# Attention's end reordered: square from PSUM, norms in two banks, roots ahead of squares, the second norm in halves, fillers moved

## The edit

On ScalarE the square of a block is taken straight from PSUM with the bias in the activation, before the biased copy; the inverse root of a block stands ahead of the next block's square and reads its norm from PSUM. The clamp on VectorE goes: Ln gets a tiny bias, and the root is bounded by a minimum in the residual's first operation, while the gain moves to the second. The norms alternate between two banks. GpSimd scales seven of the eight query tiles, VectorE the last. The second layer norm, its transposes and its split are done in two halves of 256 columns; the silu table is loaded after the copies. The late key products move from step 0 to step 1, two filler matmuls (FILL) are added at step 4, and WARM goes from 5 to 4.

```diff
--- before.py
+++ after.py
@@ -38,9 +38,11 @@
 LAG, GATED_LAG, OUT_LAG, OUT_FIRST = 3, 2, 3, 20
 HALVED = range(1, DUOS - 3)
 GATED, GATES = 4, 3
-WARM = 5
+FILL, WARM = 2, 4
+X2_HALVES = [slice(0, 256), slice(256, 512)]
 LN_EPS, RMS_EPS = 1e-5, 1e-6
 NORM_SCALE = 2.0 ** 20
+RN_MOST, TINY = 1e12 / 2.0 ** 10, 1e-30
 EXP_TOP = 80.0
 LOG_EXP = "natural_log_exp_and_others"
 
...
@@ -173,6 +175,7 @@
         r3, y3 = sb("r3", [P, H]), sb("y3", [P, H])
 
         q_ps = [bank[0], bank[1], bank[4]]
+        x2t_ps, norm_ps = [prep_ps, att_ps[0]], [prep_ps, q_ps[2]]
 
 
         names = (["xt", "cw", "cb", "bdt", "dsk", "a", "wx", "wdt", "wk", "wv", "wo", "wq", "bo", "gain", "us", "wout",
...
@@ -313,6 +316,7 @@
             pool.memset(blocks[:, :], 0.0)
             pool.memset(wo_sb[:, :, :], 0.0)
             pool.memset(eps_ln[:, :], LN_EPS)
+            pool.memset(tiny[:, :], TINY)
             pool.memset(eps_rms[:, :], RMS_EPS).then_inc(const_step, 1)
             pool.wait_ge(const_step, 1)
             pool.affine_select(out=ident[:, :], in_=ident[:, :], compare_op=ALU.not_equal, fill=1.0, base=0,
@@ -412,7 +416,7 @@
             pool.wait_ge(att_full, len(ATT))
             load_ffn("dw", dw, down_w)
 
-            for t in range(TILES):
+            for t in range(TILES - 1):
 
                 pool.wait_ge(qr_done, t + 1)
                 if t >= 2:
@@ -588,14 +592,13 @@
                 to = slice(c * P, (c + 1) * P)
                 if c == 0:
                     need(act, "bo")
+                act.activation(usq[:, to], att_ps[c % 2][:, 0:P], ACT.Square, bias=bo_sb[:, :]).then_inc(usq_done, 1)
                 act.activation(u2[:, to], att_ps[c % 2][:, 0:P], ACT.Identity, bias=bo_sb[:, :]).then_inc(u2_done, 1)
-                act.wait_ge(u2_done, c + 1)
-                act.activation(usq[:, to], u2[:, to], ACT.Square).then_inc(usq_done, 1)
 
             def inverse_norm(c):
                 to = slice(c * P, (c + 1) * P)
-                act.wait_ge(bound_done, c + 1)
-                act.activation(rn[:, to], rn[:, to], ACT.Ln, scale=NORM_SCALE).then_inc(norm_log, 1)
+                act.wait_ge(norm_full, c + 1)
+                act.activation(rn[:, to], norm_ps[c % 2][:, to], ACT.Ln, bias=tiny[:, :], scale=NORM_SCALE).then_inc(norm_log, 1)
                 act.wait_ge(norm_log, c + 1)
                 act.activation(rn[:, to], rn[:, to], ACT.Exp, scale=-0.5).then_inc(norm_root, 1)
 
@@ -617,16 +620,16 @@
                     exp_queries(t)
                 if 1 <= t <= 2:
                     late_mat(t - 1)
+                if t >= 8 and t % BC == 0:
+                    inverse_norm((t - 8) // BC)
                 if 6 <= t < TILES + 6 and t % BC == 0:
                     attention_out((t - 6) // BC)
-                if t >= 9 and t % BC == 1:
-                    inverse_norm((t - 9) // BC)
-            inverse_norm(KC - 1)
             inverse_root(rstd[:, :], mv[:, 1:2], eps_ln[:, :], 1)
+            for h, some in enumerate(X2_HALVES):
+                act.wait_ge(x2t_full, h + 1)
+                act.activation(x2t_hi[:, 2 * h:2 * h + 2, :], x2t_ps[h][:, some].rearrange("p (c t) -> p c t", c=2),
+                               ACT.Copy).then_inc(x2t_hi_done, 1)
             act.preload_act_table_set("silu_and_others")
-            act.wait_ge(x2t_full, 1)
-            act.activation(x2t_hi[:, :, :], prep_ps[:, :].rearrange("p (c t) -> p c t", c=KC),
-                           ACT.Copy).then_inc(x2t_hi_done, 1)
 
             def ffn_silu(n):
                 w = FGROUPS[n][1]
@@ -859,18 +862,24 @@
                     dve.wait_ge(q_norm, t - 1)
                 dve.reciprocal(qr[:, t % 2, :], qz[:, t % 2, :]).then_inc(qr_done, 1)
 
-            def bound_norm(c):
-                dve.wait_ge(norm_full, c + 1)
-                dve.tensor_scalar(rn[:, c * P:(c + 1) * P], prep_ps[:, c * P:(c + 1) * P], 1e-24, None,
-                                  ALU.max).then_inc(bound_done, 1)
+            def last_queries():
+                t = TILES - 1
+                dve.wait_ge(qr_done, TILES)
+                dve.wait_ge(eq_t_full, t - 1)
+                dve.tensor_tensor(
+                    eq[:, t % 2, :].rearrange("p (h d) -> p h d", h=HEADS),
+                    xq[:, t % QRING, :].rearrange("p (h d) -> p h d", h=HEADS),
+                    qr[:, t % 2, :].unsqueeze(2).to_broadcast([P, HEADS, DH]), ALU.mult).then_inc(q_last, 1)
 
             def residual_x2(c):
                 to = slice(c * P, (c + 1) * P)
                 dve.wait_ge(norm_root, c + 1)
-                dve.scalar_tensor_tensor(out=u2[:, to], in0=u2[:, to], scalar=g8[:, 0:1], in1=rn[:, to],
-                                         op0=ALU.mult, op1=ALU.mult).then_inc(u2_step, 1)
+                dve.wait_ge(u2_done, c + 1)
+                dve.scalar_tensor_tensor(out=u2[:, to], in0=rn[:, to], scalar=RN_MOST, in1=u2[:, to],
+                                         op0=ALU.min, op1=ALU.mult).then_inc(u2_step, 1)
                 dve.wait_ge(u2_step, c + 1)
-                dve.tensor_tensor(u2[:, to], u2[:, to], x1[:, to], ALU.add).then_inc(u2_sum, 1)
+                dve.scalar_tensor_tensor(out=u2[:, to], in0=u2[:, to], scalar=g8[:, 0:1], in1=x1[:, to],
+                                         op0=ALU.mult, op1=ALU.add).then_inc(u2_sum, 1)
                 dve.wait_ge(u2_sum, c + 1)
                 return dve.bn_stats(bn[:, c, :], u2[:, to])
 
@@ -878,27 +887,29 @@
             for t in range(TILES + 7):
                 if t < TILES:
                     query_maxima(t)
-                if t == 0:
-
-                    for c in range(2):
-                        keys("mat", BC - 1, c)
                 if 2 <= t < TILES + 2:
                     query_sums(t - 2)
                 if t < TILES:
                     subtract_maxima(t)
+                if t == 1:
+
+                    for c in range(2):
+                        keys("mat", BC - 1, c)
                 if 2 <= t < TILES + 2:
                     invert_sums(t - 2)
-                if t >= 8 and t % BC == 0:
-                    bound_norm((t - 8) // BC)
+                if t == TILES + 1:
+                    last_queries()
                 if t >= 10 and t % BC == 0:
                     residual_x2((t - 10) // BC)
             residual_x2(KC - 1).then_inc(ln_step, 1)
             dve.wait_ge(ln_step, 3)
             dve.bn_aggr(mv[:, :], bn[:, :, :].rearrange("p c k -> p (c k)")).then_inc(ln_step, 1)
-            layernorm(1, u2[:, :], u2[:, :], x2_done)
-            dve.wait_ge(x2t_hi_done, 1)
-            dve.tensor_tensor(x2t_lo[:, :, :], prep_ps[:, :].rearrange("p (c t) -> p c t", c=KC),
-                              x2t_hi[:, :, :].bitcast(F32), ALU.subtract).then_inc(x2t_lo_done, 1)
+            for h, some in enumerate(X2_HALVES):
+                layernorm(1, u2[:, some], u2[:, some], x2_done)
+            for h, some in enumerate(X2_HALVES):
+                dve.wait_ge(x2t_hi_done, h + 1)
+                dve.tensor_tensor(x2t_lo[:, 2 * h:2 * h + 2, :], x2t_ps[h][:, some].rearrange("p (c t) -> p c t", c=2),
+                                  x2t_hi[:, 2 * h:2 * h + 2, :].bitcast(F32), ALU.subtract).then_inc(x2t_lo_done, 1)
             need(dve, "gs", "ds", "us")
 
             def gate_scaled(n):
@@ -1179,7 +1190,10 @@
                           start=True, stop=True).then_inc(q_full, 1)
 
             def queries_by_channel(t):
-                pe.wait_ge(q_norm, t + 1)
+                if t < TILES - 1:
+                    pe.wait_ge(q_norm, t + 1)
+                else:
+                    pe.wait_ge(q_last, 1)
                 if t >= 2:
                     pe.wait_ge(eq_t_done, t - 1)
                 for k in range(KC):
@@ -1203,9 +1217,11 @@
 
             def norms(c):
                 pe.wait_ge(usq_done, c + 1)
-                if c > 0:
-                    pe.wait_ge(bound_done, c)
-                pe.matmul(prep_ps[:, c * P:(c + 1) * P], blocks[:, :], usq[:, c * P:(c + 1) * P],
+                if c == 1:
+                    pe.wait_ge(q_sub, TILES - 2)
+                if c >= 2:
+                    pe.wait_ge(norm_log, c - 1)
+                pe.matmul(norm_ps[c % 2][:, c * P:(c + 1) * P], blocks[:, :], usq[:, c * P:(c + 1) * P],
                           start=True, stop=True).then_inc(norm_full, 1)
 
             need(pe, "wq")
@@ -1213,9 +1229,12 @@
             for t in range(TILES + 7):
                 if t < TILES:
                     queries(t)
-                if t == 0:
+                if t == 1:
                     for c in range(2):
                         keys("mat", BC - 1, c)
+                if t == 4:
+                    for _ in range(FILL):
+                        pe.matmul(prep_ps[:, :], ones[:, :], x1[:, :], start=True, stop=True)
                 if 4 <= t < TILES + 4:
                     queries_by_channel(t - 4)
                 if 5 <= t < TILES + 5:
@@ -1225,11 +1244,12 @@
 
```

(21 more changed lines are left out.)

## The program it belongs to

```python
x = _layernorm(x + _L0_attn_ref(x, ...))          # x1 in the kernel
# _L0_xattn_ref(x, ctx, ctx, ...):
qh = jax.nn.softmax(qh, axis=-2) * SCALE           # per token and head, over 64 channels
out = jnp.einsum('bhde,bhdn->bhen', context, qh)
out = jnp.einsum('bcn,oc->bon', out, Wo) + bo[None, :, None]
norm = jnp.maximum(jnp.sqrt(jnp.sum(out * out, axis=1, keepdims=True)), 1e-12)
return out / norm * g * np.sqrt(DIM)
x = _layernorm(x + xattn)                          # x2
hidden = jax.nn.silu(gate_out) * up_out            # gate_out, up_out: x2 by ternary weights with scales
```

## The kernel as it stood

| | value |
|---|---|
| time, median of 3 runs | 174.97 us (174.95 to 175.0) |
| profiled execution, own time | 175.04 us |
| its span on the slowest core (core 2) | 173.5 us |
| spans of cores 0, 1, 3, 4, 6, 7 | 171.6, 171.8, 171.6, 171.7, 171.1, 171.7 us |
| span of core 5 | 172.3 us |
| busy on core 2: PE, DVE, ACT, POOL | 81%, 62%, 53%, 51% |
| granted TensorE clock, 122 to 124 us: core 2 | 0.50 |
| the same on cores 0, 4, 6 | 0.58, 0.50, 0.76 |
| the same on cores 1, 3, 5, 7 | 1.00 each |
| chain of waits, by engine | PE 53%, DVE 15%, issue 11%, DMA 8%, POOL 5%, ACT 4% |

### Its profile

The page is one execution under the profiler, slowest core; times in us unless marked ns, Lnnn a source line. Parts: engine busy times, 40 slices in busy tenths (PEclk is TensorE's granted clock), DMA queues, the critical chain, the costliest instruction groups (busy, mean ns, idle before and its releaser), DMA issues.

```text
span 173.5 us, 3109 instructions; the slowest of 8 cores (171.1 to 173.5 us)
## 1 busy us (share of the span) xinstructions
PE 140.1 (81%) x826; PEld 109.0 (63%) x826; DVE 108.1 (62%) x210; ACT 91.5 (53%) x250; POOL 88.0 (51%) x96
## 2 busy tenths in 40 slices
PE   0099877799069499799999999895998887999960
PEld 0199776588067288557766888341778844889860
DVE  0008645866089999973999971459976552346462
ACT  1115558989774559765774610127757644144521
POOL 7914009989335999999799990212447000000000
PEclk9999999999858969999999999999699999999999
DMA  5799924999200399800000000299999910000001
GB/s 113 216 293 343 278 25 162 227 304 215 70 0 0 106 302 257 249 0 0 4 0 0 0 4 0 88 288 321 274 312 247 366 79 2 0 0 4 0 0 60
DMA packets 7072, 22.58 MB, mean 130 GB/s; under 512 B 3296, under 2 KB 3824, under 8 KB 6032
## 3 DMA queue, kind: packets, MB, share of 16 engines
q1 hardware_dynamic: 5440, 11.28, 24.6%
q0 software_dynamic: 864, 11.01, 20.4%
q10 hardware_dynamic: 752, 0.10, 0.4%
HBM read 22.12 MB, written 0.27 MB: 129 GB/s over the span
## 4 chain that ended last, share of the span: by engine, by line
PE 53%; DVE 15%; issue 11%; DMA 8%; POOL 5%; ACT 4%; SPq 1%; DVEq 1%; ACTq 0%; POOLq 0%
PE bank L1246 7%; PE bank L1046 7%; PE bank L958 4%; PE bank L1020 4%; PE bank L1055 4%; PE bank L1099 4%; DMA win<-in_w_in 4%; DMA c<-in_ctx 4%; DVE state L734 4%; PE bank L1200 3%; PE bank L1178 3%; PE bank L1269 2%; PE bank L1228 2%; POOL diag_lo L358 2%; PE bank L1186 2%
## 5 line engine op out<-in xcount | busy, mean ns | idle before, releaser
L376 POOL TENSOR_TENSOR prod<-state,c_all 128x512 f32<-128x512 f32 x31 | 40.4, 1323 | 8.9 <-DVE state L734 8.7
L509 ACT ACTIVATE decay<-dt,neg_a 128x126 f32<-128x126 f32 x128 | 38.9, 390 | 6.5 <-DVE state L734 6.4
L734 DVE TENSOR_TENSOR_SCAN state<-decay,bank 128x512 f32<-128x512 f32 x32 | 37.8, 1206 | 3.3 <-PE bank L1020 3.0
L1020 PE MATMUL bank<-diag_hi,du_t 128*128 128x512 f32 x32 | 16.9, 530 | 8.7 <-DVE du_t L725 5.9
L1046 PE MATMUL bank<-prod,ident 128*128 128x128 f32 x160 | 22.1, 288 | 0.0
L1046 PEld LDWEIGHTS bank<-prod,ident 128*128 128x128 f32 x160 | 20.9, 204 | 1.7 <-issue 1.5
L958 PE MATMUL bank<-xt,win 128*128 128x128 f32 x64 | 9.8, 321 | 8.3 <-DMA win<-in_w_in 8.3
L383 POOL TENSOR_TENSOR prod<-prod 128x512 f32<-128x512 f32 x12 | 15.3, 1274 | 1.7
L670 DVE SCALAR_TENSOR_TENSOR xs<-bank,cw,xs 128x126 f32<-128x126 f32 (+2 forms) x24 | 6.8, 339 | 14.0 <-ACT xs L448 13.6
L958 PEld LDWEIGHTS bank<-xt,win 128*128 128x128 f32 x64 | 9.3, 234 | 8.2 <-issue 8.2
L1020 PEld LDWEIGHTS bank<-diag_hi,du_t 128*128 128x128 f32 x32 | 6.3, 197 | 13.0 <-issue 12.7
(11 more groups left out here) (165 smaller groups left out, 294.5 us busy)
## 6 DMA issues: line engine op xcount, KB each, us to landing
win<-in_w_in SPq DMA_DIRECT2D x8, 512.0 KB, 11.7
gw<-in_gate_w POOLq DMA_DIRECT2D x2, 1792.0 KB, 13.9
uw<-in_up_w POOLq DMA_DIRECT2D x2, 1792.0 KB, 14.0
dw<-in_down_w POOLq DMA_DIRECT2D x2, 1792.0 KB, 22.3
wout<-in_w_out SPq DMA_DIRECT2D x1, 2048.0 KB, 14.1
c_all<-c_rows SPq DMA_DIRECT2D x1, 1024.0 KB, 6.3
gs_bc<-in_gate_s SPq DMA_DIRECT2D x1, 896.0 KB, 15.1
c<-in_ctx SPq DMA_DIRECT2D x4, 128.0 KB, 5.7
```

The source lines that it names most:

```text
L376: pool.tensor_tensor(prod[:, q % PRING, :, b * L:(b + 1) * L], state[:, u % SRING, :, :], c_all[:, h * GH:(h + 1) * GH, b * L:(b + 1) * L] ...
L509: ins = act.activation(decay[:, q % DRING, :, n, 1:L], dt[:, d, :].rearrange("p (b l) -> p b l", b=BC)[:, :, 1:L], ACT.Exp, scale=neg_a[:, ...
L734: dve.tensor_tensor_scan(state[:, u % SRING, :, :].rearrange("p n l -> p (n l)"), decay[:, q % DRING, b, :, :].rearrange("p n l -> p (n l) ...
L1020: mm = pe.matmul(to[:, :], du_t[:, pair_slot(p), d % 2, b, :], diag[:, b, h * GH:(h + 1) * GH, :].rearrange("p n l -> p (n l)"), start=(di ...
```

## Measured

The kernel now needs 1.0% less time.

| | before | after |
|---|---|---|
| time, median of 7 runs | 174.95 us | 173.08 us |
| ratio, 95% interval | | 0.9897 (0.9874 to 0.992) |
| span of the slowest core in the profiled execution | 173.5 us | 171.8 us |
| its cores with a granted clock of 0.50 between 119 and 125 us | 4 of 8 | none |
| normalisation of x1 to the end of the last attention matmul, clock up | 24.30 us | 24.32 us |

A forecast was written before the change was run, and what follows sets the result against it. It took core 2, the slowest, to set the end through a serial tail, with TensorE bounding the tiles after the clock's fall. Tail 1.7 us plus 1.4 us beyond made 3.1: 174.97 becomes 171.9 us, between 171.0 and 173.4.

The forecast's parts named there:

- the tail: Serial chain on core 2 from the last attention matmul to the first gate matmul, 7.4 us: about 1.7 us less.
- the square no longer behind the biased copy: In the tail, the square no longer waits for the biased copy: 0.46 us less, from 138.37 to 138.83.
- the clamp gone: In the tail, VectorE's clamp of the norms goes: 0.29 us and its gap, 0.38 us.
- the halves of the second norm: Normalisation to gate matmul, 2.16 us at full width: halves of normalisation, transposes and copy take about 0.8 us less.
- the third block's residual: In the tail, the early residual of the third block is out of the way: another 0.1 us less.
- The fused add: In the tail, a fused add gives 0.05 us back.
- The clock's fall: Core 2, granted clock 0.50 at 122 to 123 us: two fillers remove some 3 us at half clock, about 1.5 us.
- The first tile's earlier start: Ahead of the tail, moving the late keys starts the first tile some 0.3 us earlier.
- core 5's lead: Core 5, at full clock, ends only 1.2 us before core 2; slowest core gains about 1.4 us beyond the tail.
- The strongest way to the other side: Clock falls during gate matmuls: half clock for 4 us adds over 4 us, ending near 176; chance of slower 0.04.
- The silu load behind the copies: After the tail's copies, the silu table load moves behind them and still ends before the first silu.

## Review

### Why the prediction had the direction right and the gain 1.3 us too large

It forecast 3.1 us less and a time of 171.9 us, range 171.0 to 173.4. Measured were 1.80 us less (1.03% of 174.95, by the ratio of 0.9897) and a median of 173.08 us, inside the range. The main cause is the shorter serial tail: 1.27 us less on every core between the last attention matmul and the first gate matmul (7.39 to 6.12). The other 0.53 us, by difference, is put down to the fallen clock, which 4 of 8 cores had in the profile before and none after (points 2 and 4). The forecast had 1.7 us for the tail and 1.4 us for the work ahead of it, so 0.4 us of the miss lies in the tail and 0.9 us ahead of it. With the tail's edits alone the kernel took 1.16 us less (ratio 0.9934). With the fillers and the moved keys alone it took 0.60 us less (0.9966, an interval that reaches 1.0). The two add up to 1.76 of 1.80, closer than intervals of 0.6 us to either side promise. Inside, 0.44 us cancels: the moved keys shorten the attention loop by it, and the tail's edits lengthen the loop by 0.45 (point 3).

1. **The tail was forecast at 1.7 us and gave 1.27.** Right: the square no longer behind the biased copy (0.46 forecast, 0.40 measured from the last attention matmul to the norm matmul, as the square with its bias takes 0.37 us where it took 0.31) and the clamp gone (0.38 forecast, 0.39 measured). Mis-sized: the halves of the second norm, 0.8 forecast and 0.56 measured; with them alone undone the distance from the normalisation to the first gate matmul grew from 1.60 to 2.16 us. I had halved durations, but one half of the normalisation takes 0.41 us and both 0.73 together where one piece took 0.55, and one half of the copy 0.38 and both 0.71 where one took 0.60: much of an instruction's time does not shrink with its width. Wrong: the 0.1 for the third block's residual, which gave nothing (VectorE starts on the last block 0.17 us after its root, before 0.16). Not counted: Ln now reads PSUM with a bias tile and takes 0.37 us where out of SBUF without one it took 0.31, which with the root lengthens the stretch by 0.05. Other activations of the kernel, nearly as wide, take 0.39 us out of SBUF with such an operand and 0.27 us out of PSUM without, so the operand seems to be what costs. The fused add costs 0.03 (0.05 forecast). The sum 0.40 + 0.39 + 0.56 - 0.05 - 0.03 is the 1.27.

2. **The clock's fall was read rightly, and it costs less than its length says.** The step "it lasts some 3 us at half clock, which costs about 1.5 us, and TensorE bounds the following tiles" failed on its size. The cores with a fallen clock took 25.4 to 25.55 us from the normalisation of x1 to the last attention matmul, those without 24.30: 1.1 to 1.25 us. On core 2 the granted clock was 0.80 from 121 to 122 us and 0.50 from 122 to 125, a loss worth 1.7 us of full clock. But at full clock TensorE is not the bound all through that stretch: it waits 0.36 us for GpSimd's second tile (core 5 before), and on the cores with a fallen clock that gap is gone. So the slower matmuls partly fill such waits. With the fillers no core's clock fell, in the 40 core profiles of the five kernels that have them; in the 24 of the three kernels without them it fell on 7 cores (4, 2 and 1 of 8), each after 1.99 to 2.02 us without a matmul. With the fillers alone taken out it fell on one of eight, and the kernel stood at 0.9935 instead of 0.9897, with intervals that overlap. By the Trainium skill ("TensorE: Matmul & The Clock Gate", What's actually happening) the cold level is 1.2 GHz and the warm one 2.4 GHz, and how many matmuls run cold differs from run to run of the same kernel. The traces agree with the two levels, by granted clocks of 0.50 and 1.00, and they show a like difference between cores: with 1.99 us without a matmul on all eight, four fell and four did not.

3. **The first tile's earlier start gave nothing, and that was not foreseen.** I gave it 0.3 us. It starts 0.43 us earlier, and with the fillers and moved keys alone the loop ended 0.44 us earlier (23.86 instead of 24.30 at full clock). The whole change is at 24.32. So on a core whose clock was up, the attention loop gained nothing: 0.46 us are lost again. (What is lost was the moved keys' gain, not the fillers': without the fillers the loop is as long, 24.32 us.) Two new waits took it. First, 0.29 us: the memset of the new constant on GpSimd. With that one instruction moved to VectorE the second query tile was scaled 0.14 us after its reciprocal instead of 0.44, and the loop ended at 24.03 on all cores. TensorE passes the delay on, as it runs without a gap from that tile to the last queries. Second, 0.17 us: the inverse root now stands on ScalarE ahead of the last tile's copy out of PSUM, which TensorE waits for. That is read from traces, not isolated: with the fillers and moved keys alone the copy starts 22.00 us after the normalisation of x1, with the whole change but the memset on VectorE 22.16, behind transposes that start at 21.07 in both. It pays: with the square ahead of the root instead, the loop was 0.37 us longer and the tail 0.38.

4. **The slowest core, where the forecast missed most.** I took core 2, with its fallen clock, as the slowest core, and core 5's lead of 1.2 us over it as the limit of the gain beyond the tail: 1.4 us, of which the time shows 0.53. From the normalisation of x1 to the first gate matmul a core with its clock up has 31.69 us before and 30.43 after, 1.26 less and nothing of it beyond the tail; a core with a fallen clock has 32.8 to 32.9 before, 2.4 to 2.5 more than after. Which core is slowest changes: in the profiled runs here the last core reached the normalisation of x1 between 112.9 and 115.2 us, by earlier work that the change leaves alone. That the 1.80 us lie between 1.26 and 2.4 fits a fall that hits some cores by chance and costs only where it meets a late core. This is argued from the distances; no run separates it.

5. **The strongest way to the other side** was a clock that falls in the gate matmuls; it stayed at 1.00 on all cores from 126 to 150 us, with one warming matmul fewer. The silu load behind the copies cost nothing, as forecast: the first silu starts 3.00 us behind the first gate matmul in both kernels.

Open stays why one memset of 0.1 us at 3.2 us of the program delays an instruction some 117 us later. That it does is shown; the mechanism isn't. On core 5 only the second tile is late: the other tiles start 0.15 us (the first) and 0.20 to 0.28 us (the later ones) after their reciprocals, with the memset as without.

### What to carry over

Measure a change by distances inside a core, between two instructions that both kernels have, next to the time: here they mostly repeat within 0.03 us at the same clock (at worst 0.1), while the time of the slowest core moves by a per cent. When halving a stage, take the duration of a half from a row of that width, not half of the whole's. And when a stage that was moved forward doesn't end earlier, follow it instruction by instruction on each engine: the loss sat in one late start on GpSimd and in one queue position on ScalarE.

### What the runs showed of the hardware

- After 1.99 to 2.02 us without a matmul the granted clock went from 1.00 to 0.50 on 7 of 24 cores, in three kernels that had this stretch on every core; under one and the same program some cores fell and others did not. With 1.9 us of filler matmuls in it the clock fell on none of 40.
- One more small instruction early in GpSimd's program delayed one later instruction, which does not depend on it, by 0.29 us or a little more on all 8 cores in each of the five kernels that had it.
- Width and duration: VectorE's normalisation 0.55 us for 512 columns and 0.73 for two of 256 (0.41 each, overlapping); ScalarE's copy out of PSUM 0.60 and 0.71 (0.38 each).
- An operand tile on ScalarE: Ln of 128 columns took 0.31 us out of SBUF without one and 0.37 us out of PSUM with one. An Exp of 126 columns out of SBUF with one (as its scale) took 0.39 us, and a copy of 128 columns on 32 partitions out of PSUM without one 0.27, so these rows put the extra time down to the operand and not to PSUM.
